# A ViT block with a mixture of experts: the fp16 high and low parts of tiles 8 to 24 of the normed tokens made on GpSimd instead of on ScalarE and VectorE

## The diff under test

GpSimd makes the high parts (a copy from f32 to fp16, written to two places) and the low parts (a subtraction, f32 minus fp16 to fp16) of tiles 8 to 15 and 16 to 24. The copies leave steps 1 and 7 of ScalarE, the subtractions leave steps 1 and 7 of VectorE. Tiles 0 to 7 stay where they were. GpSimd starts each part when VectorE signals that it is normed, and its subtraction waits for its own copy. This comes after the low part of the records of the image before and ahead of the scatter of that image's records.

```diff
@@ -131,7 +131,6 @@
     KEYS_AT = {8: 4, 16: 8}
     TOP = 4 * CROWS + 2
     ROWS = (slice(0, TOP), slice(TOP, H))
-    HIGH_AT = {1: 1, 7: 2}
 
     EARLY_CONV = {STEPS - 3: 0, STEPS: 1}
     EARLY_LOGITS = STEPS + 1
@@ -545,6 +544,20 @@
             pool.dma_start(recs.rearrange("(p r) c -> p r c", p=P),
                            fillrec[:, :].unsqueeze(1).broadcast_to([P, FT, REC])).then_inc(s_fill, 16)
 
+            def split_parts(t):
+
+                for part in range(1, NPART):
+                    s = NORM[part]
+                    n = s.stop - s.start
+                    pool.wait_ge(s_xn, t * NPART + (part + 1))
+                    settle(pool)
+                    nc.gpsimd.tensor_copy(v3[:, s, :].rearrange("p t (a d) -> p t a d", d=D)[:, :, 0:3:2, :],
+                                          nsqr[part].unsqueeze(2).broadcast_to([P, n, 2, D])).then_inc(s_vh, 1)
+                    pool.wait_ge(s_vh, t * NPART + (part + 1))
+                    settle(pool)
+                    nc.gpsimd.tensor_tensor(v3[:, s, D:2 * D], nsqr[part], v3[:, s, 0:D],
+                                            ALU.subtract).then_inc(s_v3, 1)
+
             def record_low(b):
 
                 pool.wait_ge(s_rh, b + 1)
@@ -585,10 +598,12 @@
                 scatter_pair(i, 0)
                 scatter_pair(i, 1)
 
+            split_parts(0)
             for b in range(0, B - 1):
                 next_image(b)
                 scatter_results(b)
                 record_low(b)
+                split_parts(b + 1)
                 scatter_image(b)
             scatter_results(B - 1)
             record_low(B - 1)
@@ -1045,8 +1060,6 @@
                                          accum_out=rs[:, m, u:u + 1]).then_inc(s_exp, 1)
                     if g in LATE_TURN:
                         keys_out(b, LATE_TURN[g])
-                    if g in HIGH_AT:
-                        high_parts(b, HIGH_AT[g])
                     for q in range(4):
                         if g == TURN_STEPS[q]:
                             records_out(b, q // 2, q % 2)
@@ -1471,12 +1484,8 @@
                         dve.wait_ge(s_eh, b * CASTS + casts(g + 1))
                     nc.vector.tensor_tensor(el[:, g % HR, :], e32[:, g % ER, :], eh[:, g % HR, :],
                                             ALU.subtract).then_inc(s_el, 1)
-                    if g == 1:
-                        low_parts(b, 1)
                     if 2 <= g < 6:
                         norm_step(b, 2, g - 2, normc.link)
-                    if g == 7:
-                        low_parts(b, 2)
                     if b and g in PLACE:
                         PLACE[g](b - 1)
                     for q in range(4):
```

## The computation

```python
# x: (16, 64, 56, 56) -> h: (16, 3136, 64) by a gated 3x3 convolution, cls token in front: N = 3137
# 
h = concatenate([cls_tok, tok(x)], axis=1)
h = h + attn(layernorm(h))         # the stage of the change
h = h + ffn(layernorm(h), ...)     # 8 experts, each token goes to one

def attn(t):                       # keys, queries and values are the same normed tokens
    scores = einsum('bnd,bmd->bnm', t, t) / sqrt(64)
    return einsum('bnm,bmd->bnd', softmax(scores), t)
```

## Where the time went without the edit

| | |
|---|---|
| time, median of 3 | 4184.24 us (4178.86 to 4184.78) |
| profiled execution, its own time | 4184.97 us |
| profiled execution, span of the trace | 4183.2 us |
| TensorE busy | 3804.5 us (91%) |
| VectorE busy | 3465.9 us (83%) |
| ScalarE busy | 2886.8 us (69%) |
| GpSimd busy | 1327.9 us (32%) |
| mean granted clock of TensorE | 0.956 of full |
| chain that ended last | TensorE 55%, VectorE 27%, issue 9%, ScalarE 8%, GpSimd 1% |

### One profiled run, no edit

One profiled execution on the slowest core, in us unless ns is written; L12 is line 12 of the kernel. 1 busy time (PEld: TensorE's weight loads), 2 busy tenths in 40 slices (PEclk: granted clock), 3 DMA queues, 4 the chain that ended last, 5 costly groups with the idle time before them and its releaser, 6 DMA issues.

```text
span 4183.2 us, 76041 instructions
## 1 busy us (share of the span) xinstructions
PE 3804.5 (91%) x26064; PEld 2272.1 (54%) x26064; DVE 3465.9 (83%) x5742; ACT 2886.8 (69%) x5922; POOL 1327.9 (32%) x1068
## 2 busy tenths in 40 slices
PE   7998989899898998989899898999989899898974
PEld 2655646465464655646465564645646465564653
DVE  7879879788897979889798897979889798897972
ACT  5857768586775858667586776858677586776842
POOL 1123405142241523405142241523305142241426
PEclk9999999999999999999999999999999999999976
DMA  5000203021030300203021020301203021020001
GB/s 99 12 19 21 53 9 68 18 56 29 10 60 16 62 23 26 51 9 61 15 49 27 8 54 14 55 20 23 44 6 55 14 44 26 5 51 14 19 22 31
DMA packets 174775, 136.04 MB, mean 33 GB/s; under 512 B 78463, under 2 KB 153675, under 8 KB 174408
## 3 DMA queue, kind: packets, MB, share of 16 engines
q0 software_dynamic: 43728, 76.65, 10.3%
q1 hardware_dynamic: 129990, 53.55, 5.2%
q10 hardware_dynamic: 690, 0.98, 0.1%
HBM read 89.84 MB, written 60.40 MB: 36 GB/s over the span
## 4 chain that ended last, share of the span: by engine, by line
PE 55%; DVE 27%; issue 9%; ACT 8%; POOL 1%; DMA 0%; SPq 0%; DVEq 0%; POOLq 0%; ACTq 0%
PE ps L773 17%; PE ps L736 15%; DVE att L1472 7%; PE ps L613 5%; DVE att L1470 5%; PE ps L627 4%; PE ps L713 3%; PE ps L701 3%; PE ps L642 2%; PE ps L793 2%; DVE flat L1204 2%; ACT att L1044 2%; ACT th L936 2%; ACT att L1041 1%; DVE st L1169 1%
## 5 line engine op out<-in xcount | busy, mean ns | idle before, releaser
L1472 DVE TENSOR_TENSOR att<-att 128x785 f16<-128x785 f32 x1600 | 1549.7, 977 | 150.6 <-ACT att L1044 89.2
L1044 ACT ACTIVATE att<-ps 128x785 f32<-128x785 f32 x1600 | 1327.3, 832 | 313.4 <-PE ps L736 263.2
L773 PE MATMUL ps<-att,v 128*128 128x393 f16 (+1 forms) x6400 | 1346.3, 333 | 37.6 <-DVE att L1472 18.2
L736 PE MATMUL ps<-kA 128*128 128x393 f16 (+1 forms) x3200 | 1058.0, 331 | 34.7 <-ACT att L1044 18.5
L736 PE MATMUL ps<-kB,kA 128*128 128x393 f16 (+1 forms) x3200 | 1058.1, 331 | 0.0
L575 POOL DMA_INDIRECT out_dram<-fo,fidx x560 | 700.0, 1250 | 1055.8 <-DVE fo L1518 804.2
L563 POOL DMA_INDIRECT expert_records<-rec,slot x400 | 478.3, 1196 | 1211.4 <-DVE slot L1375 1094.4
L773 PEld LDWEIGHTS ps<-att,v 128*128 128x128 f16 x6400 | 585.8, 98 | 457.0 <-DVE att L1472 60.7
L1470 DVE CAST att<-att 128x785 f16<-128x785 f32 x1008 | 591.4, 587 | 84.2 <-ACT att L1044 47.2
L1041 ACT ACTIVATE att<-ps 128x785 f16<-128x785 f32 x592 | 493.5, 834 | 163.7 <-PE ps L736 159.1
L736 PEld LDWEIGHTS ps<-kA 128*128 128x128 f16 x3200 | 312.4, 98 | 308.7 <-ACT att L1044 51.3
(11 more groups left out here) (193 smaller groups left out, 3603.3 us busy)
## 6 DMA issues: line engine op xcount, KB each, us to landing
frec<-expert_records SPq DMA_DIRECT2D x70, 528.0 KB
xpa<-in_x_dram POOLq DMA_DIRECT2D x30, 784.0 KB
xpb<-in_x_dram POOLq DMA_DIRECT2D x30, 784.0 KB
out_dram<-rec SPq DMA_DIRECT2D x16, 768.0 KB
out_dram<-fo,fidx POOLq DMA_INDIRECT x560
expert_records<-rec,slot POOLq DMA_INDIRECT x400
expert_records<-fillrec POOLq DMA_DIRECT2D x1, 2112.0 KB, 14.9
att<-in_L_ffn_w_dram SPq DMA_DIRECT2D x2, 512.0 KB
```

What stands on the lines that cost most here:

```text
L736: last = nc.tensor.matmul(dst, kA[:, P * m:P * m + P], keys[:, u * UQ + off:u * UQ + off + n], start=keys is kA, stop=keys is kB)
L773: last = nc.tensor.matmul(dst, v3[:, m, 0:2 * D], part[:, k % HR, off:off + n], start=m == 0 and part is eh, stop=m == NT - 1 and part is el)
L1044: nc.scalar.activation(e32[:, g % ER, :], pair(2 * (g % 2)), ACT.Exp, scale=float(D) ** -0.5, accum_out=rs[:, m, u:u + 1]).then_inc(s_exp, 1)
L1472: nc.vector.tensor_tensor(el[:, g % HR, :], e32[:, g % ER, :], eh[:, g % HR, :], ALU.subtract).then_inc(s_el, 1)
```

## Forecast, written ahead of the run

In the first ten steps ScalarE is nearly full and TensorE waits in steps 3 and 9 for VectorE's low parts. Step 3's gain cancelled, step 9 late: net 0.8 to 2.0 us an image, some 20 us over 16; 4204 us, range 4160 to 4230.

## Measured

New time over old: 1.0082, so slower.

The changed kernel takes 4216.36 us (median of 4, 4215.35 to 4219.16) against 4183.09 us for the kernel before on the same chip: ratio 1.0082, 95% interval 1.0065 to 1.01. It is 33 us slower, 2.1 us for each of 16 images.

The account below looks back on a forecast made before the run.

Parts of the forecast that it names:

- The engines take turns: Steps 3 and 9: GpSimd's new instructions and VectorE's back-to-back two-operand subtractions of the exponentials (0.93 us each) alternate.
- Step 3, a gain of 1.0 us cancelled by one subtraction in the way: Tiles 8 to 15: undisturbed ready 1.0 us before the transposes started; one VectorE subtraction (0.93 us) in the way cancels this.
- Step 9, two subtractions in the way, 2.1 us late: Tiles 16 to 24: two VectorE subtractions in the way (1.9 us) plus 0.2 us make the transposes 2.1 us late.
- 0.2 us for being longer undisturbed: Step 9: even undisturbed, GpSimd has tiles 16 to 24 ready at 598.3, 0.2 us late.
- ScalarE's freed time hides little, since it waits for the transposes: Step 9: time freed on ScalarE hides little of the 2.1 us, as it waits for these transposes to copy the keys.
- The other side, 4159 us if the engines run side by side: Step 3 gains 1.0 us, ScalarE passes on 0.6 us: 16 x 1.6 = 26 us; faster by over 0.2%: chance 0.27.

## Afterwards

### Why the prediction was right on the time, and where its steps were off

The main cause: GpSimd's copies and subtractions and VectorE's subtractions of two on-chip operands delay each other. The parts of tiles 16 to 24 come 1.40 us later in every image, 1.17 us of it by this, and TensorE's longer wait for them is followed by a stretch at a lower granted clock. With GpSimd instructions of nearly the same length that only write and read nothing in their place, the kernel took 4162.67 us, against 4216.36 us with the change and 4183 us before.

- **The time: right, in part by luck.** The forecast was 4204 us, 4160 to 4230, slower by over 0.2% at 0.60; measured 4216.36 us. The loss of 33 us was put at 20. Two errors ran against each other: the lateness of step 9 was put 0.7 us too large (11 us over 16 images), and the clock, which cost 20 us, had no term.
- **The engines take turns: right, and the main point.** It was expected from the crowded queue of VectorE alone, with no row that showed the two side by side. After the change three of VectorE's subtractions took 3.87 us in place of 2.8 and four took 5.65 us in place of 3.7, and GpSimd's three instructions in those stretches took 0.55, 0.63 and 0.62 us more than their rate alone. When GpSimd's instructions only wrote, four took 3.63 us. The Trainium skill, "SBUF — State Buffer", section "Who interferes with whom", says that a VectorE instruction with two SBUF inputs contends with a GpSimd instruction that reads SBUF and not with one that only writes it. The traces agree on both halves, with 5.65 us beside the reading instructions and 3.63 us beside the writing ones.
- **Step 3, a gain of 1.0 us cancelled by one subtraction in the way: nearly right.** GpSimd waited 0.63 us there and not 0.93. The transposes came 0.31 us earlier after the norm, and the norm of the last tiles came 0.49 us later after them, a loss of 0.18 us an image. The second term was not forecast: VectorE lost time to GpSimd too (three subtractions 3.87 us). With only tiles 8 to 15 moved the kernel took 4196.34 us, more than these 3 us explain.
- **Step 9, two subtractions in the way, 2.1 us late: the step that was mis-sized.** The transposes came 1.40 us later after the norm (4.66 against 3.26 us). Each GpSimd instruction waited only for the rest of one subtraction, 0.55 and 0.62 us, and not for whole ones. The other part of the sum, 0.2 us for being longer undisturbed, fits the rest (1.40 - 1.17 = 0.23 us), though by luck: the copy of 1152 elements was guessed at 1.5 us and comes to 1.17 us by the rate of the smaller copy, and the signals between the engines were put at 0.1 us and take some 0.4 us (0.17 ahead of the copy, 0.18 between the two, 0.05 behind). The norm before the change also ended at 595.6 us and not at 595.5. With only these tiles moved the kernel took 4216.84 us, the whole loss.
- **What was left out: the clock.** The forecast had no term for it. Before the change the granted clock behind step 9 was 1.00 in every image; after it, 0.50 to 0.68 for the next 3.5 us. From the transposes to the exponential of step 12 it took 7.30 us, and 5.89 us with matmuls that keep TensorE busy in the waits of steps 3 and 9; those brought 20 us back (4196.78 us), while the same kind of matmuls in the kernel before brought nothing (4184.77 us), though without them its clock was low behind step 3 in every image. So 20 of the 33 us need both the lateness and the lower clock, and 12 us are left when the clock is kept up.
- **ScalarE's freed time hides little, since it waits for the transposes: right in what came out, but not for that reason.** With the clock kept up, the stretch behind step 9 is 5.89 us against 6.86 us in the kernel before with its clock kept up as well, so the freed time would hide 1.0 of the 1.40 us. The lower clock takes it back: the stretch is 7.30 us, 0.36 us longer than the 6.94 us before.
- **The other side, 4159 us if the engines run side by side: the size was right for its condition.** With GpSimd's reads gone and its length about kept the kernel took 4162.67 us, and the transposes of step 3 came 1.14 us earlier after the norm (forecast 1.0 us).

### What to carry to other kernels

Before moving arithmetic to an idle GpSimd, look at what VectorE runs at that moment: an instruction of VectorE with two on-chip operands and a reading instruction of GpSimd cost each other their time, here 1.17 us on GpSimd and some 2.0 us on VectorE (5.65 against 3.63 us) in one stretch. Take the moved work's end, and not its busy time, as the price, and look at what waits for it. Where TensorE is what waits, read the granted clock behind the wait as well, and in more than one image: the parts came 1.40 us late, and from the last norm operation to the exponential of step 12 it took 1.76 us more, although ScalarE had been freed of a copy there. A low clock is worth mending only where TensorE sets the pace: keeping it up brought 20 us in one kernel and nothing in the other.

### What the runs showed of the hardware that was not expected

- In the third image waits of TensorE of 2.1 us (before, step 3) and 2.6 us (after, step 9) were followed by a granted clock of 0.56 and 0.64, a wait of 1.5 us (before, step 9) by 1.00. The length of the wait alone does not decide it: a wait of 2.19 us with memsets in GpSimd's place was followed by 1.00.
- A GpSimd copy from f32 to fp16 ran at 1.0 ns an element (1.04 us for 1024), its subtraction at 2.0 ns (3.21 us for 1600); a memset of fp16 took 1.06 us for 1152 elements, and an iota (an instruction that writes a number sequence, here zeros) 0.65 us for 576.
- A GpSimd instruction that waited got its turn behind the one subtraction of VectorE that was under way, although VectorE had the next one ready: it took 0.55 to 0.63 us more than by its rate, less than one subtraction of 0.93 us.
